# Attention's row sums: pairs of pairs added on GpSimd ahead of TensorE's products with ones

## The chip, the cores and the metric

The kernel runs on one core of a Trainium2 chip. The metric is the device time of one execution in microseconds (us): 4136.28 us, the median of 3 runs (4135.94 to 4138.05). In what follows PE is TensorE, PEld its weight loads, DVE VectorE, ACT ScalarE, POOL GpSimd and SP SyncE.

## The reference, cut to what matters

The program is a causal attention block with ALiBi (16 heads of 32 columns, 4096 rows, 512 columns in all) beside a mixture-of-experts block (32 experts, 4 a row, and a shared expert). The change touches attention alone, and the loading of the raw weights `wo`:

```python
xn = _layernorm(x, axis=-1)
q, k, v = heads(xn @ wq + bq), heads(xn @ wk + bk), heads(xn @ wv + bv)
scores = jnp.einsum('bhqd,bhkd->bhqk', q, k) / jnp.sqrt(jnp.float32(hd))
scores = scores + (bias + causal)[None]
attn = jax.nn.softmax(scores, axis=-1)
out = jnp.einsum('bhqk,bhkd->bhqd', attn, v)
x = x + (out.transpose(0, 2, 1, 3).reshape(B, S, D) @ wo + bo) + _L0_ffn_ref(xn, ...)
```

The softmax needs, for each query row, the sum over all keys of exp(score - maximum). How this sum is formed is what changes.

## The kernel before, in words

The stages run one after the other: projections, routing, the shared expert, attention, the output product, the experts. Attention lies between about 1297 and 3568 us of the span.

**Units.** A head is cut into NB = 8 units of 512 query columns, j = 0 to 7 (unit number u = 8 x head + j). The keys come in tiles of 128, and two key tiles make a *pair*. Unit j has 2j + 2 pairs, so a head has 72 pairs and the program 1152. For each pair PE forms two score tiles with the keys on the partitions (`score` steps, L922, into the three PSUM tiles `ps_b`; on the diagonal a mask product follows, L926). ACT takes the exponential of each into `ex` (L735), a ring of P_SLOTS = 8 pairs. In between, PE forms the scores of later units the other way round (`max` steps, L900, into the three `ps_a`), from which DVE takes the row maxima (L791) that the exponentials will need.

**Bursts.** Every two pairs PE does a `burst` (L934 and on), placed three pairs behind the scores it reads. It multiplies the four exponential tiles with the values (L942): each product gives 32 rows, so four lie side by side in the array and make one *round*, and each of them is two records of the trace (x8 for a round). For the sums POOL adds the two exponential tiles of each pair into the tile `both` (L769), a ring of 8; then PE multiplies `both` with a matrix of ones (L948), also 32 rows a product, four products a round, summing into `ps_s`. One `both` tile is one product. The unsummed pairs are gathered until there are SUMS = 4, so the sums come in every second burst and at the end of a unit. Unit 0 has no adds: its four exponential tiles go straight into one round (L952). Rounds in units 0 to 7: 1, 1, 2, 2, 3, 3, 4, 4, together 20 a head. In units 2 to 7 the last pair lies on the diagonal and only its last 256 columns are computed.

**Ends of units.** After a unit's last burst ACT copies `ps_o` and `ps_s` out (L743, L744; a plan step `out`). A later `comb` step folds the four groups of 32 rows on PE (L963), and DVE divides (L814, L818). In the trace the L743 row marks the end of a unit.

**The order.** `attention_plan` writes one list of steps, and each engine walks through the same list and takes its own steps; semaphores do the rest. `max` steps are spread at an even rate over the pairs, except that in the last two heads they are used up early, so that the last unit has none. Each queue is strictly in order of the list. What PE waits for before a burst: the exponentials (`b_free`), and with sums `both_done`, POOL's counter of adds. What ACT and POOL wait for before they reuse a slot: `v_done`, the counter of finished bursts, at the burst that sums the pair.

**wo.** After unit 2's `comb` SP loads the raw output weights into the tile `raw_wo` of attention's own memory; around unit 8 ACT rounds them (`wo_hi`) and POOL takes the remainder (L760, `wo_lo`). Near the end SP loads attention's rows from DRAM into `kept["att"]` for the output stage.

Of the kernel before, what the change touches and what calls it, by code (L numbers as in the profile page):

```python
# [6 lines left out]
ALU = mybir.AluOpType  # L7
# [520 lines left out]
GROUP = 2  # L528
SUMS = 4
BEHIND = 3  # L530
# [5 lines left out]
def first_column(j, kt):  # L536

    return 2 * P if j > 1 and kt >= TB * j + 2 else 0


def attention_plan():
# [46 lines left out]
    windows, outs, combs, loads, unsummed = [], [], [], [], []  # L588
    burst_of = {}

    def burst():
        nonlocal n_v
        u, first, p0, n = windows.pop(0)
        unsummed.extend(range(first, first + n))
        sums = 0
        if len(unsummed) == SUMS or p0 + n == 2 * (u % NB) + 2:
            sums = len(unsummed)
            for waiting in unsummed:
                burst_of[waiting] = n_v
            unsummed.clear()  # L600
        plan.append(("burst", u, n_v, first, p0, n, sums))
# [42 lines left out]
    return plan, numbers, burst_of  # L644


def attention_phase(nc, t, kept):


    ctx, sb, ps, sem = open_scope(nc)  # L650
    plan, numbers, burst_of = attention_plan()
    R_MAX = 3 * HD + 2
    R_ALL = R_MAX + 2
    LOADS = 16 * 8
    with ctx:
# [3 lines left out]
        ex = sb("at_ex", [P, P_SLOTS, 2, BLK])  # L659
        both = sb("at_both", [P, P_SLOTS, BLK])  # L660
        part_max = sb("at_part_max", [P, TB, S // MAXW])
# [16 lines left out]

        raw_wo = sb("at_raw_wo", [P, KC, D])
        wo, table = kept["wo"], kept["table"]  # L680
        wo_loaded = sem("at_wo_loaded")
        wo_hi = sem("at_wo_hi")
# [20 lines left out]

        def pairs_added(pair):

            h, p = divmod(pair, NB * (NB + 1))
            return h * (NB * (NB + 1) - 2) + max(0, p - 2)

        def wait_taken(eng, pair):

            if pair >= P_SLOTS:
                eng.wait_ge(v_done, burst_of[pair - P_SLOTS] + 1)

        def wait_piece(eng, h, c):
# [8 lines left out]
        with nc.Block() as block:  # L723
            @block.scalar
            def _(act):
                act.dma_start(mask_f[:, :], t["masks"]).then_inc(masks_loaded, 16)
                for step in plan:
                    if step[0] == "score":
                        _, u, b, kt, c0 = step
                        pair = b // 2  # L730
                        act.wait_ge(b_done, b + 1)
                        if b % 2 == 0:

                            wait_taken(act, pair)
                        act.activation(ex[:, pair % P_SLOTS, b % 2, c0:], ps_b[b % 3][:, c0:],  # L735
                                       ACT.Exp).then_inc(b_free, 1)
                    if step[0] == "out":
                        _, u, n_v = step

                        act.wait_ge(v_done, n_v + 1)  # L740
                        if u >= 2:
                            act.wait_ge(a_done, numbers["comb", u - 2] + 1)
                        act.activation(o_sb[:, u % 2], ps_o[:, :], ACT.Copy).then_inc(o_free, 1)  # L743
                        act.activation(s_sb[:, u % 2], ps_s[:, :], ACT.Copy).then_inc(o_free, 1)  # L744
                        if u == NB:
                            act.wait_ge(wo_loaded, 16)
                            act.activation(wo[:, 0], raw_wo[:, :, :], ACT.Copy).then_inc(wo_hi, 1)
                        if u % NB == NB - 1:
                            act.sem_inc(head_done, 1)

            @block.gpsimd
            def _(pool):

                pool.memset(as_f32(q[1][3 * HD:R_ALL, :]), 1.0).then_inc(ones_done, 1)  # L754
                pool.wait_ge(ones_done, 1)
                pool.memset(ones[:, :], 1.0).then_inc(ones_done, 1)
                for step in plan:
                    if step == ("comb", NB):
                        pool.wait_ge(wo_hi, 1)
                        pool.tensor_tensor(wo[:, 1], raw_wo[:, :, :], as_f32(wo[:, 0]), ALU.subtract).then_inc(wo_lo, 1)  # L760
                    if step[0] == "score" and step[2] % 2 == 1:
                        _, u, b, kt, c0 = step
                        pair = b // 2
                        s = pair % P_SLOTS
                        if u % NB == 0:
                            continue
                        pool.wait_ge(b_free, b + 1)
                        wait_taken(pool, pair)
                        pool.tensor_tensor(both[:, s, c0:], ex[:, s, 0, c0:], ex[:, s, 1, c0:],  # L769
                                           ALU.add).then_inc(both_done, 1)  # L770

            @block.vector
# [49 lines left out]
            def _(sp):  # L822
# [20 lines left out]
                for step in plan:  # L843
# [41 lines left out]
            def _(pe):  # L885
# [4 lines left out]
                for step in plan:  # L890
# [38 lines left out]
                    if step[0] == "burst":  # L929
# [896 lines left out]
```

## Time and profile before

| | us |
|---|---|
| median of 3 runs | 4136.28 |
| the profiled execution | 4138.65 |
| its span, first to last instruction | 4136.9 |
| PE busy | 3854.3 (93%) |
| DVE busy | 2452.7 (59%) |
| POOL busy | 1994.5 (48%) |
| ACT busy | 1766.3 (43%) |
| POOL's adds L769 in attention, 1120 | 1363.6 |
| PE's products L948, 2240 records | 334.8 |
| PE's products L942, 4608 records | 612.5 |

Busy time is the union of an engine's instructions. Matmuls overlap one another, so the length of one record (about 592 ns for L948) is not what it costs; the distance between starts is. The granted clock was 1.00 of full speed in all of attention.

### The profile page before, as it was taken

The page shows a single profiled execution, that of the slowest core. Times are in us where ns is not written, and L with a number is a line of the kernel's source. Part 1 is how long each engine was busy: PE and PEld are TensorE (multiplying, and loading weights), DVE is VectorE, ACT ScalarE, POOL GpSimd, SP SyncE. Part 2 cuts the span into 40 slices and gives each one's busy share as a digit, 9 for nine tenths or more (in the row PEclk, how much of TensorE's full clock was granted, in tenths as well). Part 3 has the DMA queues.
Part 4 walks back from the last instruction along what each step waited for, and adds up shares of the span by engine and source line. Part 5 has one row for each costly group of instructions (what it writes and reads, how often), then busy time and mean ns, then how long its engine had stood idle before and what let it go on. Part 6 is the DMA issues. An engine that isn't in the chain of part 4 may idle for free. (4 is left out here: it accounts for less than half of the span.)

```text
span 4136.9 us, 65840 instructions
## 1 busy us (share of the span) xinstructions
PE 3854.3 (93%) x23012; PEld 2412.2 (58%) x23012; DVE 2452.7 (59%) x4402; ACT 1766.3 (43%) x3188; POOL 1994.5 (48%) x2047
## 2 busy tenths in 40 slices
PE   5998299999976999999999999999999999889998
PEld 4766188888863444444444444444444444579998
DVE  6775622222235667667676676776676666356665
ACT  1110200000002555555555555555555555346664
POOL 4452555400002665565566555655655565315554
PEclk9999599999997999999999999999999999999999
DMA  4666411111103011111111110111111110378887
GB/s 165 246 223 236 134 42 42 41 42 44 44 31 86 11 37 28 32 31 33 28 31 36 29 32 27 37 28 32 31 33 31 29 36 5 135 232 225 228 231 170
DMA packets 228892, 332.11 MB, mean 80 GB/s; under 512 B 40704, under 2 KB 124032, under 8 KB 226560
## 3 DMA queue, kind: packets, MB, share of 16 engines
q1 hardware_dynamic: 197296, 273.22, 20.3%
q0 software_dynamic: 18432, 33.67, 4.6%
q10 hardware_dynamic: 12896, 21.70, 1.6%
q8 instruction: 162, 2.65, 0.3%
q14 instruction: 106, 0.87, 0.1%
HBM read 210.33 MB, written 118.16 MB: 79 GB/s over the span
## 5 line engine op out<-in xcount | busy, mean ns | idle before, releaser
L769 POOL TENSOR_TENSOR at_both<-at_ex 128x512 f32<-128x512 f32 x1120 | 1363.6, 1233 | 963.7 <-ACT at_ex L735 960.8
L791 DVE TENSOR_REDUCE at_part_max<-at_ps_a 128x1 f32<-128x512 f32 (+3 forms) x2304 | 1358.5, 638 | 566.4 <-PE at_ps_a L900 501.5
L735 ACT ACTIVATE at_ex<-at_ps_b 128x512 f32<-128x512 f32 (+1 forms) x2304 | 1206.7, 586 | 811.2 <-PE at_ps_b L922 535.8
L900 PE MATMUL at_ps_a<-at_k,at_q 98*128 98x512 f32 (+3 forms) x2304 | 948.0, 413 | 62.9 <-DVE at_max_row L808 31.4
L922 PE MATMUL at_ps_b<-at_q,at_k 100*128 100x512 f32 (+1 forms) x2304 | 986.6, 432 | 19.7 <-DMA at_q<-at_max_row 9.0
L922 PEld LDWEIGHTS at_ps_b<-at_q,at_k 100*128 100x128 f32 x2304 | 439.3, 191 | 504.2 <-issue 288.1
L942 PE MATMUL at_ps_o<-at_ex,at_v 128*32 128x512 f32 (+1 forms) x4608 | 612.5, 587 | 0.4 <-POOL at_both L769 0.4
L900 PEld LDWEIGHTS at_ps_a<-at_k,at_q 98*128 98x128 f32 x2304 | 447.9, 194 | 181.7 <-DVE at_part_max L791 40.1
L1295 PE MATMUL sh_ps_h<-sh_fT,kept_shared_in 128*128 128x512 f32 x2112 | 495.9, 391 | 22.5 <-DMA sh_fT<-scratch_fT_part 22.5
L1295 PEld LDWEIGHTS sh_ps_h<-sh_fT,kept_shared_in 128*128 128x128 f32 x2112 | 398.3, 189 | 106.7 <-DMA sh_fT<-scratch_fT_part 23.4
L1247 DVE TENSOR_TENSOR sh_hid<-sh_ps_h,sh_gate 128x512 f32<-128x512 f32 x88 | 60.8, 691 | 540.1 <-ACT sh_gate L1228 540.1
L1228 ACT ACTIVATE sh_gate<-sh_ps_h 128x512 f32<-128x512 f32 x88 | 52.6, 598 | 667.3 <-PE sh_ps_h L1295 667.3
L948 PE MATMUL at_ps_s<-at_both,at_ones 128*32 128x512 f32 x2240 | 334.8, 574 | 0.0
L1582 PE MATMUL ex_ps_h<-ex_xT,ex_w_in 128*128 128x256 f32 (+1 forms) x2304 | 283.8, 283 | 15.2 <-DVE ex_hid L1535 11.3
L1582 PEld LDWEIGHTS ex_ps_h<-ex_xT,ex_w_in 128*128 128x128 f32 (+1 forms) x2304 | 279.0, 181 | 21.1 <-DVE ex_hid L1535 14.1
L1307 PE MATMUL sh_ps_y<-kept_shared_out,sh_hid_part 128*128 128x512 f32 x1056 | 253.7, 389 | 0.0
L1307 PEld LDWEIGHTS sh_ps_y<-kept_shared_out,sh_hid_part 128*128 128x128 f32 x1056 | 198.2, 188 | 41.4 <-DVE sh_hid_part L1253 0.3
L754 POOL MEMSET at_q<- 4x4096 f32 x1 | 3.5, 3506 | 411.3 <-POOLq L1167 411.3
L814 DVE RECIPROCAL at_inv<-at_ps_a 128x128 f32<-128x128 f32 x128 | 122.5, 957 | 127.0 <-PE at_ps_a L963 127.0
L1417 POOL DMA_INDIRECT out_x<-ex_y,ex_to x64 | 103.5, 1618 | 183.0 <-ACT ex_y L1483 173.2
L948 PEld LDWEIGHTS at_ps_s<-at_both,at_ones 128*32 128x32 f32 x2240 | 82.9, 110 | 176.8 <-issue 168.1
L509 PE MATMUL pr_ps_m<-pr_xT,kept_w_qkv 128*128 128x512 f32 x768 | 185.9, 398 | 0.0
(161 smaller groups left out, 3675.5 us busy)
## 6 DMA issues: line engine op xcount, KB each, us to landing
at_q<-scratch_q_part SPq DMA_DIRECT2D x384, 64.0 KB
at_k<-scratch_k_part SPq DMA_DIRECT2D x384, 64.0 KB
kept_raw_in<-in_w_gate SPq DMA_DIRECT2D x32, 704.0 KB, 5.0
kept_raw_in<-in_w_up SPq DMA_DIRECT2D x32, 704.0 KB, 6.8
scratch_fT_part<-pr_fT SPq DMA_DIRECT2D x8, 2048.0 KB, 17.6
scratch_q_part<-pr_qk_part SPq DMA_DIRECT2D x16, 1024.0 KB, 5.3
scratch_k_part<-pr_qk_part SPq DMA_DIRECT2D x16, 1024.0 KB, 8.3
sh_fT<-scratch_fT_part SPq DMA_DIRECT2D x8, 2048.0 KB, 8.7
```

The lines of the kernel that those rows point to most:

```text
L509: mm = pe.matmul(ps_m[m % 3][:, :], *args, start=(c == 0 and n == 0), stop=(c == KC - 1 and n == 2))
L735: act.activation(ex[:, pair % P_SLOTS, b % 2, c0:], ps_b[b % 3][:, c0:], ACT.Exp).then_inc(b_free, 1)
L769: pool.tensor_tensor(both[:, s, c0:], ex[:, s, 0, c0:], ex[:, s, 1, c0:], ALU.add).then_inc(both_done, 1)
L791: dve.reduce_max(part_max[:, i % TB, k0 // MAXW:k0 // MAXW + 1], ps_a[a % A_SLOTS][:, 0:width], AX.X).then_inc(a_free, 1)
L814: dve.reciprocal(inv[:, u % 2], ps_a[a % A_SLOTS][:, P:2 * P]).then_inc(inv_done, 1)
L900: mm = pe.matmul(bank[:, 0:width], q[g][0:R_MAX, i * P:(i + 1) * P], k[g][0:R_MAX, k0:k0 + width], start=True, stop=not diagonal)
L922: mm = pe.matmul(ps_b[b % 3][:, c0:], k[g][0:R_ALL, kt * P:(kt + 1) * P], q[g][0:R_ALL, j * BLK + c0:(j + 1) * BLK], start=True, stop=r < 0)
L942: mm = pe.matmul(ps_o[y * HD:(y + 1) * HD, c0:], v[g][:, kt, :], ex[:, s, kt % 2, c0:], start=kt < TB, stop=kt >= TB * j)
L948: mm = pe.matmul(ps_s[y * HD:(y + 1) * HD, c0:], ones[:, :], both[:, s, c0:], start=p < TB, stop=p >= 2 * j + 2 - TB)
L1295: mm = pe.matmul(ps_h[n % 2][:, g], w_in[:, j, g, c, f * P:(f + 1) * P], fT[:, s, i, c], start=c == 0 and x == 0, stop=c == KC - 1 and x == 2)
L1307: mm = pe.matmul(ps_y[:, k], hid_part[:, n % 2, i, k * P:(k + 1) * P], w_out[:, j, f], start=f == 0 and x == 0, stop=f == FC - 1 and x == 2)
L1582: mm = pe.matmul(ps_h[n % 2][0:FP[f], g], w_in[:, i, b, g, c, f * P:f * P + FP[f]], xT[:, a, c], start=c == 0 and m == 0, stop=c == KC - 1 ...
```

## The change: what it does

`sum_tiles(j)` cuts the 2j + 2 pairs of a unit into a multiple of four *sum tiles*. A tile is one pair, or two neighbouring pairs, the doubled ones first. Units 0 to 7 have 0, 0, 2, 4, 2, 4, 6, 8 doubled tiles, 26 a head, and 4, 4, 4, 4, 8, 8, 8, 8 tiles (unit 0 as before). For a doubled tile POOL adds each pair as before and then the second sum onto the first, in place in `both`; this second-level add waits for the pair's own add through `both_done`. PE's rounds become 1, 1, 1, 1, 2, 2, 2, 2, together 12 a head. `both` grows to 16 slots. A burst sums as soon as four tiles are complete. A slot of `ex` is free when its values are multiplied and its first-level add is done (so ACT waits for both counters); a slot of `both` when its sum is multiplied. `raw_wo` is now the first half of `kept["att"]`, and SP waits for `wo_lo` before it loads attention's rows there.

```diff
+def sum_tiles(j):
+
+    n = 2 * j + 2
+    tiles = -(-n // (2 * TB)) * TB
+    fours = n - tiles if n > tiles else 0
+    return [(2 * i, 2 * i + 1) for i in range(fours)] + [(p,) for p in range(2 * fours, n)]
...
-        unsummed.extend(range(first, first + n))
-        sums = 0
-        if len(unsummed) == SUMS or p0 + n == 2 * (u % NB) + 2:
-            sums = len(unsummed)
-            for waiting in unsummed:
-                burst_of[waiting] = n_v
-            unsummed.clear()
-        plan.append(("burst", u, n_v, first, p0, n, sums))
+        if p0 == 0:
+            unsummed.extend(enumerate(sum_tiles(u % NB)))
+        for waiting in range(first, first + n):
+            values_of[waiting] = n_v
+        sums = []
+        while unsummed and max(p for _, tile in unsummed[:TB] for p in tile) < p0 + n:
+            sums += unsummed[:TB]
+            del unsummed[:TB]
+        for _, tile in sums:
+            for p in tile:
+                sums_of[first - p0 + p] = n_v
+        plan.append(("burst", u, n_v, first, p0, n, tuple(sums)))
...
-        both = sb("at_both", [P, P_SLOTS, BLK])
+        both = sb("at_both", [P, Q_SLOTS, BLK])
...
-        raw_wo = sb("at_raw_wo", [P, KC, D])
         wo, table = kept["wo"], kept["table"]
+        raw_wo = kept["att"][:, 0]
...
-                        if b % 2 == 0:
-
-                            wait_taken(act, pair)
+                        if b % 2 == 0 and pair >= P_SLOTS:
+
+                            act.wait_ge(v_done, values_of[pair - P_SLOTS] + 1)
+                            if pair - P_SLOTS in added:
+                                act.wait_ge(both_done, added[pair - P_SLOTS][0])
...
                         pool.wait_ge(b_free, b + 1)
-                        wait_taken(pool, pair)
-                        pool.tensor_tensor(both[:, s, c0:], ex[:, s, 0, c0:], ex[:, s, 1, c0:],
+                        if pair >= Q_SLOTS and pair - Q_SLOTS in added:
+                            pool.wait_ge(v_done, sums_of[pair - Q_SLOTS] + 1)
+                        pool.tensor_tensor(both[:, d, c0:], ex[:, s, 0, c0:], ex[:, s, 1, c0:],
                                            ALU.add).then_inc(both_done, 1)
+                        if added[pair][1] > added[pair][0]:
+
+                            pool.wait_ge(both_done, added[pair][0])
+                            one = (pair - 1) % Q_SLOTS
+                            pool.tensor_tensor(both[:, one, c0:], both[:, one, c0:], both[:, d, c0:],
+                                               ALU.add).then_inc(both_done, 1)
...
                     if step == ("comb", N_U - 2):
 
                         att_rows = t["att_v"].rearrange("(c p) (b n) -> b p c n", p=P, n=BLK)
+                        sp.wait_ge(wo_lo, 1)
...
                         if j > 0 and sums:
 
-                            pe.wait_ge(both_done, pairs_added(pair + n))
+                            pe.wait_ge(both_done, added[pair - p0 + sums[-1][1][-1]][1])
```

PE's order before, in unit 7 of a head, from the burst of pairs 2 and 3 to that of pairs 4 and 5 (`at_ps_o` are the values, `at_ps_s` the sums, L922 scores, L900 maxima):

```order
692 L942 MATMUL at_ps_o<-at_ex,at_v 32x512 x4
693 L948 MATMUL at_ps_s<-at_both,at_ones 32x512 x4
694 L922 MATMUL at_ps_b<-at_q,at_k 128x512
695 L900 MATMUL at_ps_a<-at_k,at_q 128x512
696 L922 MATMUL at_ps_b<-at_q,at_k 128x512
697 L900 MATMUL at_ps_a<-at_k,at_q 128x512
698 L904 MATMUL at_ps_a<-at_mask_q,at_ident_b 128x128
699 L922 MATMUL at_ps_b<-at_q,at_k 128x512
700 L900 MATMUL at_ps_a<-at_k,at_q 128x512
701 L922 MATMUL at_ps_b<-at_q,at_k 128x512
702 L900 MATMUL at_ps_a<-at_k,at_q 128x512
703 L942 MATMUL at_ps_o<-at_ex,at_v 32x512 x4
```

The same stretch after (L965 values, L945 scores, L923 maxima):

```order
685 L965 MATMUL at_ps_o<-at_ex,at_v 32x512 x4
686 L945 MATMUL at_ps_b<-at_q,at_k 128x512
687 L923 MATMUL at_ps_a<-at_k,at_q 128x512
688 L945 MATMUL at_ps_b<-at_q,at_k 128x512
689 L923 MATMUL at_ps_a<-at_k,at_q 128x512
690 L927 MATMUL at_ps_a<-at_mask_q,at_ident_b 128x128
691 L945 MATMUL at_ps_b<-at_q,at_k 128x512
692 L923 MATMUL at_ps_a<-at_k,at_q 128x512
693 L945 MATMUL at_ps_b<-at_q,at_k 128x512
694 L923 MATMUL at_ps_a<-at_k,at_q 128x512
695 L965 MATMUL at_ps_o<-at_ex,at_v 32x512 x4
```

The round of sums behind the burst of pairs 2 and 3 is gone; nothing else moved. In unit 7 the rounds behind pairs 2, 3 and 10, 11 go, and those behind 6, 7 and 14, 15 stay.

POOL's order before, the last adds of unit 5 and units 6 and 7 of the last head:

```order
339 L769 TENSOR_TENSOR at_both<-at_ex 128x256 [waits at_v_done,at_b_free]
340 L769 TENSOR_TENSOR at_both<-at_ex 128x512 [waits at_v_done,at_b_free] x13
341 L769 TENSOR_TENSOR at_both<-at_ex 128x256 [waits at_v_done,at_b_free]
342 L769 TENSOR_TENSOR at_both<-at_ex 128x512 [waits at_v_done,at_b_free] x15
343 L769 TENSOR_TENSOR at_both<-at_ex 128x256 [waits at_v_done,at_b_free]
```

POOL's order after, the end of the last unit, pairs 6 to 15 (L785 adds within a pair, L791 the second level):

```order
1131 L791 TENSOR_TENSOR at_both<-at_both 128x512 [waits at_both_done]
1132 L785 TENSOR_TENSOR at_both<-at_ex 128x512 [waits at_v_done,at_b_free] x2
1133 L791 TENSOR_TENSOR at_both<-at_both 128x512 [waits at_both_done]
1134 L785 TENSOR_TENSOR at_both<-at_ex 128x512 [waits at_v_done,at_b_free] x2
1135 L791 TENSOR_TENSOR at_both<-at_both 128x512 [waits at_both_done]
1136 L785 TENSOR_TENSOR at_both<-at_ex 128x512 [waits at_v_done,at_b_free] x2
1137 L791 TENSOR_TENSOR at_both<-at_both 128x512 [waits at_both_done]
1138 L785 TENSOR_TENSOR at_both<-at_ex 128x512 [waits at_v_done,at_b_free] x2
1139 L791 TENSOR_TENSOR at_both<-at_both 128x512 [waits at_both_done]
1140 L785 TENSOR_TENSOR at_both<-at_ex 128x512 [waits at_v_done,at_b_free]
1141 L785 TENSOR_TENSOR at_both<-at_ex 128x256 [waits at_v_done,at_b_free]
1142 L791 TENSOR_TENSOR at_both<-at_both 128x256 [waits at_both_done]
```

Behind every second pair there now stands a second-level add; a unit 7 has 24 adds and not 16, a unit 6 has 20 and not 14.

## Rows read from the trace of the kernel before

**Rows 1.** Busy time by engine: attention, and one head's length; columns in the first row.

```profile
core 0: us, PE busy (x) PEld busy (x) DVE busy (x) ACT busy (x) POOL busy (x), PEclk, DMA share, GB/s
...
1297.00:3568.00 2271.00, 2236.64 (x14724) 1058.60 (x14723) 1557.39 (x2893) 1333.50 (x2561) 1368.08 (x1121) 1.00 0.11 30
...
2290.00:2431.70 141.70, 140.26 (x927) 66.51 (x926) 98.85 (x184) 83.26 (x160) 85.23 (x70) 1.00 0.12 31
```

**Rows 2.** The tile `at_both`: times, ns min/median/max, first and last start.

```profile
L769 POOL TENSOR_TENSOR at_both<-at_ex x1120: 721/1279/1298, 1302.1 to 3559.1; 128x512 f32<-128x512 f32 x187
```

**Rows 3.** Timeline of PE, head 7's last unit, and the last burst: start, length, us.

```profile
2411.51 1.06 PE L942 MATMUL at_ps_o<-at_ex,at_v 128*32 128x512 f32 x8
...
2413.36 0.50 PE L922 MATMUL at_ps_b<-at_q,at_k 100*128 100x512 f32 x1
...
2415.54 1.06 PE L942 MATMUL at_ps_o<-at_ex,at_v 128*32 128x512 f32 x8
...
2416.53 0.50 PE L922 MATMUL at_ps_b<-at_q,at_k 100*128 100x512 f32 x1
...
2418.68 1.07 PE L942 MATMUL at_ps_o<-at_ex,at_v 128*32 128x512 f32 x8
...
2434.13 1.05 PE L942 MATMUL at_ps_o<-at_ex,at_v 128*32 128x512 f32 x8
...
3560.00 1.05 PE L942 MATMUL at_ps_o<-at_ex,at_v 128*32 128x512 f32 x8 [0.37 <-POOL at_both L769]
```

**Rows 4.** Timeline of ACT: copies of `ps_o`, each the end of a unit.

```profile
2294.40 0.60 ACT L743 ACTIVATE at_o<-at_ps_o 128x512 f32<-128x512 f32 x1 [1.83 <-PE at_ps_s L948]
...
2377.75 0.60 ACT L743 ACTIVATE at_o<-at_ps_o 128x512 f32<-128x512 f32 x1 [1.47 <-PE at_ps_s L948]
...
2405.21 0.60 ACT L743 ACTIVATE at_o<-at_ps_o 128x512 f32<-128x512 f32 x1 [1.46 <-PE at_ps_s L948]
...
2436.12 0.60 ACT L743 ACTIVATE at_o<-at_ps_o 128x512 f32<-128x512 f32 x1 [1.82 <-PE at_ps_s L948]
...
3561.98 0.60 ACT L743 ACTIVATE at_o<-at_ps_o 128x512 f32<-128x512 f32 x1 [2.93 <-PE at_ps_s L948]
```

**Rows 5.** Timeline of POOL, the same unit and the last two.

```profile
2399.65 1.28 POOL L769 TENSOR_TENSOR at_both<-at_ex 128x512 f32<-128x512 f32 x1 [1.11 <-ACT at_ex L735]
...
2402.78 2.51 POOL L769 TENSOR_TENSOR at_both<-at_ex 128x512 f32<-128x512 f32 x2 [1.85 <-ACT at_ex L735]
...
2407.36 2.52 POOL L769 TENSOR_TENSOR at_both<-at_ex 128x512 f32<-128x512 f32 x2 [2.07 <-ACT at_ex L735]
...
2410.71 2.56 POOL L769 TENSOR_TENSOR at_both<-at_ex 128x512 f32<-128x512 f32 x2 [0.83 <-ACT at_ex L735]
...
2415.06 2.53 POOL L769 TENSOR_TENSOR at_both<-at_ex 128x512 f32<-128x512 f32 x2 [1.79 <-ACT at_ex L735]
...
3515.97 2.51 POOL L769 TENSOR_TENSOR at_both<-at_ex 128x512 f32<-128x512 f32 x2 [1.96 <-ACT at_ex L735]
...
3559.13 0.73 POOL L769 TENSOR_TENSOR at_both<-at_ex 128x256 f32<-128x256 f32 x1 [0.64 <-ACT at_ex L735]
```

**Rows 6.** Timeline of POOL in the projection stage.

```profile
122.70 1.70 POOL L196 TENSOR_TENSOR pr_base<-pr_x,pr_xn 128x512 f32<-128x512 f32 x1
...
124.47 1.28 POOL L198 TENSOR_TENSOR pr_base<-pr_base,kept_bo 128x512 f32<-128x512 f32 x1
```

**Rows 7.** The same adds as a group, over the whole span.

```profile
L196 POOL TENSOR_TENSOR pr_base<-pr_x,pr_xn 128x512 f32<-128x512 f32 x32 | 56.9, 1778 | 8.2 <-DVE pr_xn L384 8.2
```

**Rows 8.** POOL's waits over the span: total us, times, longest.

```profile
POOL scratch_slot_token L1214 <- issue: 31.9, 96, 3.0
...
POOL scratch_slot_token L1214 <- POOL sh_tok L1209: 28.3, 32, 1.0
```

**Rows 9.** Waits of weight loads in the head of rows 1.

```profile
PEld at_ps_b L922 <- ACT at_ex L735: 9.6, 14, 0.8
...
PEld at_ps_a L900 <- DVE at_part_max L791: 2.2, 7, 0.5
```

More of the change, by code:

```diff
@@ L528 @@
 GROUP = 2
-SUMS = 4
+Q_SLOTS = 16
 BEHIND = 3
@@ L588, in attention_plan @@
     windows, outs, combs, loads, unsummed = [], [], [], [], []
-    burst_of = {}
+    values_of, sums_of = {}, {}
     def burst():
@@ L643, in attention_plan @@
             n += 1
-    return plan, numbers, burst_of
+    added, n, pair = {}, 0, 0
+    for u in range(N_U):
+        tile_of = {p: tile for tile in sum_tiles(u % NB) for p in tile}
+        for p in range(2 * (u % NB) + 2):
+            if u % NB > 0:
+                n += 1
+                first_level = n
+                if len(tile_of[p]) == 2 and p == tile_of[p][1]:
+                    n += 1
+                added[pair] = (first_level, n)
+            pair += 1
+    return plan, numbers, values_of, sums_of, added
 def attention_phase(nc, t, kept):
     ctx, sb, ps, sem = open_scope(nc)
-    plan, numbers, burst_of = attention_plan()
+    plan, numbers, values_of, sums_of, added = attention_plan()
     R_MAX = 3 * HD + 2
@@ L702, in attention_phase @@
         z_stored = [sem(f"at_z_stored{i}") for i in range(2)]
[L704 to L712, printed above, removed]
         def wait_piece(eng, h, c):
@@ L746, in _ @@
                             act.wait_ge(wo_loaded, 16)
-                            act.activation(wo[:, 0], raw_wo[:, :, :], ACT.Copy).then_inc(wo_hi, 1)
+                            act.activation(wo[:, 0], raw_wo, ACT.Copy).then_inc(wo_hi, 1)
                         if u % NB == NB - 1:
@@ L759, in _ @@
                         pool.wait_ge(wo_hi, 1)
-                        pool.tensor_tensor(wo[:, 1], raw_wo[:, :, :], as_f32(wo[:, 0]), ALU.subtract).then_inc(wo_lo, 1)
+                        pool.tensor_tensor(wo[:, 1], raw_wo, as_f32(wo[:, 0]), ALU.subtract).then_inc(wo_lo, 1)
                     if step[0] == "score" and step[2] % 2 == 1:
                         _, u, b, kt, c0 = step
-                        pair = b // 2
-                        s = pair % P_SLOTS
+                        pair, p = b // 2, kt // 2
+                        s, d = pair % P_SLOTS, pair % Q_SLOTS
                         if u % NB == 0:
@@ L865, in _ @@
                     if step == ("comb", 2):
-                        sp.dma_start(raw_wo[:, :, :], t["wo"].rearrange("(c p) n -> p c n", p=P)).then_inc(wo_loaded, 16)
+                        sp.dma_start(raw_wo, t["wo"].rearrange("(c p) n -> p c n", p=P)).then_inc(wo_loaded, 16)
                         with nc.allow_non_contiguous_dma(reason="64 KB, once"):
@@ L943, in _ @@
                                                start=kt < TB, stop=kt >= TB * j)
-                        for p in range(p0 + n - sums, p0 + n):
-                            s, y = (pair + p - p0) % P_SLOTS, p % TB
+                        for i, tile in sums:
+                            one, y = pair - p0 + tile[0], i % TB
                             if j > 0:
-                                c0 = first_column(j, 2 * p)
-                                mm = pe.matmul(ps_s[y * HD:(y + 1) * HD, c0:], ones[:, :], both[:, s, c0:],
-                                               start=p < TB, stop=p >= 2 * j + 2 - TB)
-                            else:
-                                for y in (2 * p, 2 * p + 1):
-                                    mm = pe.matmul(ps_s[y * HD:(y + 1) * HD, :], ones[:, :], ex[:, s, y % 2],
+                                c0 = first_column(j, 2 * tile[0])
+                                mm = pe.matmul(ps_s[y * HD:(y + 1) * HD, c0:], ones[:, :], both[:, one % Q_SLOTS, c0:],
+                                               start=i < TB, stop=i >= len(sum_tiles(j)) - TB)
+                            else:
+                                for y in (2 * tile[0], 2 * tile[0] + 1):
+                                    mm = pe.matmul(ps_s[y * HD:(y + 1) * HD, :], ones[:, :], ex[:, one % P_SLOTS, y % 2],
                                                    start=True, stop=True)
```

## The prediction, made before the changed kernel ran

> **What bounds the kernel now.** First the busy time by stretch [rows 1]: in attention PE is busy 2236.6 of 2271 us at full clock, DVE 69%, POOL 60%, ACT 59%; in one head, 140.3 of 141.7 us. Then PE's timeline in a late unit [rows 3], to see if the full row means full work: from one burst start to the next there are no holes, and the scores start behind the burst without one. Then who waits: the adds on POOL sit idle for ACT most of the time (the leading numbers in brackets in [rows 5]), ACT's copies wait for PE's sums [rows 4], and the weight loads' waits for ACT and DVE are 9.6 and 2.2 us of a head [rows 9], mostly beside running matmuls. So attention is paced by PE, and a round of products taken away should come back in full as long as POOL delivers in time. POOL's reserve is 141.7 - 85.2 = 56.5 us a head; the change spends most of it, so POOL's place in time decides the rest.
>
> One rule speaks against this reading. The Trainium skill (page "Trainium Kernel Development and Optimization", section "Performance Expectations") calls matmul busy time a bad metric, because matmuls are pipelined, and looks at the busy share of weight loads. That share here is 66.5 of 141.7 us, 47% [rows 1]; by it PE would be far from its limit and the rounds removed could turn into waiting. That is the second rival below.
>
> **What goes: 8 rounds a head.** A burst with sums takes 2413.36 - 2411.51 = 1.85 us from its first product to the next score, one without 2416.53 - 2415.54 = 0.99 us [rows 3]. A round of sums costs 0.86 us. 20 - 12 = 8 rounds in 16 heads: 128 x 0.86 = 110.1 us. The products' own lengths (592 ns) overlap and are not used.
>
> **What comes: 26 adds a head on POOL, 416 in all.** The full add is 1279 ns at the median and never above 1298 [rows 2]; two in a row take 2.52 us [rows 5], so the next starts 1.24 us after the first. The half-wide one takes 0.73 (start to start I take 0.70). A second-level add waits for the add just before it. The nearest row is the pair L196, L198 in another stage: same engine, shape and kind, the second in place on the first's result, with a wait on its semaphore. 122.70 + 1.70 = 124.40, and the second starts at 124.47 [rows 6]: a gap of 0.07 us, and it takes 1.28. So a second-level add starts 1.28 + 0.07 = 1.35 us after its predecessor, and adds 1.35 us to POOL's queue. Sum for a head: 64 full and 6 half first adds, 79.4 + 4.2 = 83.6 us; 24 full and 2 half second adds, 32.4 + 1.6 = 34.0; together 117.6. PE's head becomes 2436.12 - 2294.40 = 141.72 [rows 4] less 6.88, 134.8 us. On the average POOL keeps up (87%). By unit it is close: unit 6 takes PE 27.46 - 1.72 = 25.7 us and POOL 24.9; unit 7 takes PE 30.91 - 1.72 = 29.2 us and POOL 29.6.
>
> **Does a burst wait for POOL?** Unit 7, moved by the rounds gone before each point (counted from the unit's start: one behind pair 0, one behind pair 6, one behind pair 14). Pair 3's exponentials are there at 2407.36 - 0.86 = 2406.50 [rows 5]. From here POOL has no pause until pair 7 is done, since pairs 5 and 7 arrive at 2409.85 and 2413.34, before their turn: first adds of 3 to 6 take 4 x 1.24, the second adds behind 3 and 5 take 2 x 1.35, then 1.35 and 1.28 for pair 7. Done at 2406.50 + 10.29 = 2416.79. PE comes to the burst that sums them at 2418.68 - 1.72 = 2416.96 [rows 3]; POOL's end reaches PE in 0.14 us (3559.13 + 0.73 to 3560.00 [rows 3, 5]). Left: 0.03 us. The unit's last sums: POOL goes on without pause through pairs 8 to 15, 12.73 us to pair 15's start at 2429.48, then 0.80 + 0.73, done at 2431.01; PE asks at 2434.13 - 2.58 = 2431.55. Left: 0.40 us. So in heads 0 to 14 the sums are just in time, and I charge 1 us for all misses together. ACT's new wait (for the first-level add of eight pairs before) is then never last: POOL is at most 3 us late there, while eight pairs are over 14 us. The queue behind it is the next exponentials, which PE's scores wait for.
>
> The Trainium skill (page "Perfetto Trace Analysis", section "GPSIMD Engine Instruction") says to time POOL by start-to-start spacing, as I did. By the reported 1279 ns, pair 7 would be done 0.16 us later and the unit's end 0.6 us; the stalls would be 0.1 to 0.3 us a head, some 3 us in all and not 1.
>
> **The tail.** The last unit has no maxima left, so PE runs faster there and POOL does not. From pair 3 of the last head's unit 6, at 3515.97 [rows 5], POOL never pauses: 10 full and one half first adds and 5 second adds, 12.4 + 0.7 + 6.75 = 19.85; unit 7 has 15 x 1.24 + 7 x 1.35 + 0.80 + 0.73 = 29.58. Done at 3565.40. Then 0.14, and 1.98 us from the last burst's start to the copy (3560.00 to 3561.98 [rows 3, 4]): 3567.5. Without POOL the four rounds gone in these units would bring the copy to 3561.98 - 3.44 = 3558.5. Loss: 9.0 us.
>
> **The rest.** `ex` slots come free earlier or at the same burst, and `both` has 16 slots: nothing waits. With fewer rounds two bursts without sums follow each other (bursts of pairs 2, 3 and 4, 5 in unit 7), which takes away breath in which DVE and ACT caught up. Bounds: nothing, and all of the waits of rows 9 once more, 11.8 us a head or 189 us in all. DVE has 98.9 us of work and ACT 83.3 in the new 134.8 [rows 1], and most of those waits lie beside matmuls; I take 2 us. `raw_wo` in another tile moves nothing in time; its rounding on ACT and POOL is unchanged, and SP's wait for `wo_lo` comes some 118 units after the event. Later stages start when attention ends and do the same work.
>
> **Sum.** -110.1 + 9.0 + 1 + 2 = -98 us. Profiled execution 4138.65, so 4040.6; the median of the runs stands 2.4 us below that execution: 4038 us.
>
> **Rivals.**
> 1. *The wait for its own add is long; slower than before.* Second-level adds wait for POOL's own completion. Elsewhere POOL waits 28.3 / 32 = 0.88 us between its copy and the DMA that needs it [rows 8], against 0.33 us (31.9 / 96) where it waits for nothing. With 0.88 in place of 0.07, the 14 second-level adds of units 6 and 7 cost 11.3 us, of which the reserve there (54.9 - 54.5, and 0.4) takes 0.9: 10.4 us in each of 15 heads, 156, and 9 + 11.3 + 3 at the end and elsewhere. 4136.3 - 110 + 156 + 23 = 4205 us. It turns slower from a gap of about 0.5 us more than 0.07. Against it: L196 to L198 is the same kind of pair, and the other ends in a DMA.
> 2. *PE's round was partly cover.* Waits for ACT or DVE take half of each removed round: 128 x 0.43 = 55 us back, 4093 us. For it: rows 9 and the 47% above. Against: no holes in [rows 3], DVE and ACT under 75% of the new head.
> 3. *Adds in place collide with DVE.* L196 takes 1778 ns in the mean [rows 7], for a form that takes 1279 in attention. If only the second-level adds do: 14 x 0.50 - 0.9 = 6.1 us a head, 92 in all, and 9 + 7 + 3: the whole gain goes, 4137 us. If all adds did: 88 x 1.77 + 8 x 1.0 + 1.8 = 165.6 us a head, 24 more than now, about 4520. Against: L198 in place took 1.28, and 1120 adds stayed under 1.30 with DVE at 69%.
> 4. *The tail is not paid,* or only in part, since PE's own start of that stretch moves: 4029 us. It lies in the forecast's own range.
>
> **Chances.** Forecast, with 4 in it: 0.74. Rival 2: 0.12. Rival 1: 0.06. Rival 3: 0.05 for its small form, 0.03 for its large one. 0.2% (8 us) is what a measurement of this kernel can tell from no change. Faster by more: 0.74 + 0.12 and 0.01 of the mixed cases, 0.87; within: 0.05; slower: 0.08. The range runs from 4028 (all 110 us) to 4068 (a quarter of each round lost, or 2 us a head of waits on POOL).
>
> **What would show it.** L948's successor (L971) with 1408 records and not 2240, and the burst without sums still 0.99 us. POOL's second-level adds 1.28 us long, 0.07 us behind the first. Heads of 134.8 to 135.3 us, unit 7 at 29.2 and unit 6 at 25.7. At the end POOL busy without pause for some 49 us and PE waiting for `at_both` in the last units, attention ending about 98 us earlier. PE waiting for `at_both` in each unit 7 by over 1 us would speak for rivals 1 or 3; long waits for `at_ex` or `at_part_max` for rival 2. The prediction is wrong if a head takes over 137 us.

## The result, and the profile after

The changed kernel took 4043.24 us (median of 4 runs, 4042.09 to 4047.94) where the kernel before took 4136.59: a ratio of 0.9775, 95% interval 0.9764 to 0.9787. That is 93 us less; forecast were 98. A second series gave 4043.16 and 0.9776 (0.9762 to 0.9789). The profiled execution took 4042.67 us and its span 4040.9, 96.0 less than the span before; the medians differ by less, since the profiled execution of the kernel before was 2 us longer than its median and that of the changed kernel was not.

The page's first line and three groups of the kernel after (busy us, mean ns, then idle time ahead of them):

```profile
PE 3749.4 (93%) x22180; PEld 2387.3 (59%) x22180; DVE 2453.5 (61%) x4402; ACT 1766.6 (44%) x3188; POOL 2501.1 (62%) x2463
...
L785 POOL TENSOR_TENSOR at_both<-at_ex 128x512 f32<-128x512 f32 x1120 | 1365.6, 1235 | 335.7 <-ACT at_ex L750 334.7
...
L791 POOL TENSOR_TENSOR at_both<-at_both 128x512 f32<-128x512 f32 (+1 forms) x416 | 515.2, 1238 | 32.6
...
L971 PE MATMUL at_ps_s<-at_both,at_ones 128*32 128x512 f32 (+1 forms) x1408 | 223.9, 577 | 0.0
```

PE has lost 105 us of busy time, POOL gained 507. The sums' products are 1408 records where there were 2240. The adds within a pair are what they were [rows 2]; the second-level adds take 1238 ns in the mean, the half-wide ones among them, and the idle time before them, 32.6 us for 416, is the gap behind the add they wait for: 0.078 us each.

ACT's timeline after, the copies that end a unit; first the very first of them, then those that end unit 7 of head 6 and units 5, 6, 7 of head 7, then those of the last two units:

```profile
1303.45 0.60 ACT L758 ACTIVATE at_o<-at_ps_o 128x512 f32<-128x512 f32 x1 [1.48 <-PE at_ps_s L975]
...
2246.45 0.60 ACT L758 ACTIVATE at_o<-at_ps_o 128x512 f32<-128x512 f32 x1 [1.82 <-PE at_ps_s L971]
...
2326.44 0.60 ACT L758 ACTIVATE at_o<-at_ps_o 128x512 f32<-128x512 f32 x1 [1.47 <-PE at_ps_s L971]
...
2352.46 0.60 ACT L758 ACTIVATE at_o<-at_ps_o 128x512 f32<-128x512 f32 x1 [1.49 <-PE at_ps_s L971]
...
2381.67 0.60 ACT L758 ACTIVATE at_o<-at_ps_o 128x512 f32<-128x512 f32 x1 [1.82 <-PE at_ps_s L971]
...
3433.79 0.60 ACT L758 ACTIVATE at_o<-at_ps_o 128x512 f32<-128x512 f32 x1 [1.92 <-PE at_ps_s L971]
...
3464.79 0.60 ACT L758 ACTIVATE at_o<-at_ps_o 128x512 f32<-128x512 f32 x1 [7.09 <-PE at_ps_s L971]
```

Before, the first copy and the last but one were (the last is at 3561.98 [rows 4]):

```profile
1305.55 0.60 ACT L743 ACTIVATE at_o<-at_ps_o 128x512 f32<-128x512 f32 x1 [1.48 <-PE at_ps_s L952]
...
3538.62 0.60 ACT L743 ACTIVATE at_o<-at_ps_o 128x512 f32<-128x512 f32 x1 [0.97 <-PE at_ps_s L948]
```

A head takes 2381.67 - 2246.45 = 135.22 us, where it took 141.72 [rows 4]. Unit 7 takes 29.21 (30.91 before), unit 6 takes 26.02 (27.46 before). And the very last unit takes 31.00 us, longer than any other, although it has no maxima left. Before it took 23.36. From the first such copy to the last attention takes 3464.79 - 1303.45 = 2161.34 us, against 3561.98 - 1305.55 = 2256.43: 95.1 us less. The stages ahead of it and behind it make up the other 0.9 us of the two profiles.

### The profile page after: what moved, and what is told of

The parts are those of the page before. It is cut to its first block and busy times, and to the rows that moved or that the text cites. A ratio compares the mean times of both kernels' runs of the same rounds, so it can differ in the third digit from the quotient of the medians.

```text
span 4040.9 us, 64425 instructions
## 1 busy us (share of the span) xinstructions
PE 3749.4 (93%) x22180; PEld 2387.3 (59%) x22180; DVE 2453.5 (61%) x4402; ACT 1766.6 (44%) x3188; POOL 2501.1 (62%) x2463
## 5 line engine op out<-in xcount | busy, mean ns | idle before, releaser
L785 POOL TENSOR_TENSOR at_both<-at_ex 128x512 f32<-128x512 f32 x1120 | 1365.6, 1235 | 335.7 <-ACT at_ex L750 334.7
L923 PE MATMUL at_ps_a<-at_k,at_q 98*128 98x512 f32 (+3 forms) x2304 | 948.8, 414 | 62.9 <-DVE at_max_row L830 31.5
L945 PE MATMUL at_ps_b<-at_q,at_k 100*128 100x512 f32 (+1 forms) x2304 | 987.7, 432 | 19.7 <-DMA at_q<-at_max_row 7.9
L945 PEld LDWEIGHTS at_ps_b<-at_q,at_k 100*128 100x128 f32 x2304 | 440.0, 191 | 505.8 <-ACT at_ex L750 258.1
L965 PE MATMUL at_ps_o<-at_ex,at_v 128*32 128x512 f32 (+1 forms) x4608 | 613.3, 587 | 9.9 <-POOL at_both L791 6.8
L923 PEld LDWEIGHTS at_ps_a<-at_k,at_q 98*128 98x128 f32 x2304 | 448.0, 194 | 181.8 <-DVE at_part_max L813 40.2
L791 POOL TENSOR_TENSOR at_both<-at_both 128x512 f32<-128x512 f32 (+1 forms) x416 | 515.2, 1238 | 32.6
L971 PE MATMUL at_ps_s<-at_both,at_ones 128*32 128x512 f32 (+1 forms) x1408 | 223.9, 577 | 0.0
```

What stands on the lines that cost most here:

```text
L785: pool.tensor_tensor(both[:, d, c0:], ex[:, s, 0, c0:], ex[:, s, 1, c0:], ALU.add).then_inc(both_done, 1)
L791: pool.tensor_tensor(both[:, one, c0:], both[:, one, c0:], both[:, d, c0:], ALU.add).then_inc(both_done, 1)
L923: mm = pe.matmul(bank[:, 0:width], q[g][0:R_MAX, i * P:(i + 1) * P], k[g][0:R_MAX, k0:k0 + width], start=True, stop=not diagonal)
L945: mm = pe.matmul(ps_b[b % 3][:, c0:], k[g][0:R_ALL, kt * P:(kt + 1) * P], q[g][0:R_ALL, j * BLK + c0:(j + 1) * BLK], start=True, stop=r < 0)
```

## The experiments

Each ratio below is the time against that of the kernel before in the same series; there its medians were 4136.28, 4137.53 and 4136.88 us.

**The rounds alone.** POOL's second-level adds are left out, so the sums lack a part:

```diff
                 n += 1
                 first_level = n
-                if len(tile_of[p]) == 2 and p == tile_of[p][1]:
-                    n += 1
                 added[pair] = (first_level, n)
...
-                        act.activation(s_sb[:, u % 2], ps_s[:, :], ACT.Copy).then_inc(o_free, 1)
+                        act.activation(s_sb[:, u % 2], ps_s[:, :], ACT.Copy, bias=1.0).then_inc(o_free, 1)
```

> The 8 rounds a head are taken away, but POOL's second-level adds are left out, so the row sums miss the second pair of each doubled tile (1.0 is added to each sum on its way out of PSUM, so that none is zero; the output is not the reference's). Theory: each round was worth 0.855 us and POOL's queue costs all of the rest: 128 x 0.855 = 109.4 us less than before, less 2 us at most, 4027 to 4030 us; heads of 134.9 us, unit 6 of a head 25.75 us, last unit about 21.7 us. Rival (DVE and ACT take part of the round's cover): heads stay at 135.2 us and unit 6 at 26.0, 4032 us or more, whatever POOL does.

Measured: 4029.64 us, ratio 0.9741 (0.9727 to 0.9754). ACT's timeline, the first copy, the ends of units 5, 6, 7 of head 7 and of the last two units:

```profile
1307.24 0.60 ACT L756 ACTIVATE at_o<-at_ps_o 128x512 f32<-128x512 f32 x1 [1.48 <-PE at_ps_s L973]
...
2328.70 0.60 ACT L756 ACTIVATE at_o<-at_ps_o 128x512 f32<-128x512 f32 x1 [1.46 <-PE at_ps_s L969]
...
2354.48 0.60 ACT L756 ACTIVATE at_o<-at_ps_o 128x512 f32<-128x512 f32 x1 [1.49 <-PE at_ps_s L969]
...
2383.66 0.60 ACT L756 ACTIVATE at_o<-at_ps_o 128x512 f32<-128x512 f32 x1 [1.83 <-PE at_ps_s L969]
...
3432.75 0.60 ACT L756 ACTIVATE at_o<-at_ps_o 128x512 f32<-128x512 f32 x1 [1.00 <-PE at_ps_s L969]
...
3454.56 0.60 ACT L756 ACTIVATE at_o<-at_ps_o 128x512 f32<-128x512 f32 x1 [3.11 <-PE at_ps_s L969]
```

Unit 6 takes 25.78 us, unit 7 29.18, the last unit 21.81. From the first copy to the last it is 2147.3 us, 109.1 less than before (by the medians of the whole kernel 106.6: the stages outside attention differ by up to 7 us in sum between single profiles). The 128 rounds gave 0.852 us each, nearly all of the 0.855 to 0.86 read from the burst starts [rows 3]. So PE was the bound and no other engine took over; the rival of the lost cover falls. Against this run the changed kernel pays 14.0 us for POOL, and it pays them in two places: 3.7 us in heads 0 to 14, nearly all of it in unit 6 (0.23 us each, 0.24 in the head shown), and 10.3 us in the last two units (1.1 and 9.2).

**The last unit alone.** Only there the tiles are single pairs again:

```diff
-def sum_tiles(j):
+def sum_tiles(j, u):
 
     n = 2 * j + 2
     tiles = -(-n // (2 * TB)) * TB
     fours = n - tiles if n > tiles else 0
+    if u >= N_U - 1:
+        return [(p,) for p in range(n)]
```

> Only the very last unit (unit 7 of head 15) goes back to one pair a tile: 8 second-level adds fewer on POOL, 2 rounds more on PE. Theory: POOL's 29.6 us of adds set the last unit's 31.0 us; with 19.4 us of adds PE sets it again, 23.4 us and up to 1 us of lag from unit 6, and PE has no idle stretch that lowers its clock: 6 to 8 us less than the changed kernel, 4035 to 4037 us. Rival (the last unit is long for PE's lowered clock or the end's transfers, not for POOL's queue): the 2 rounds come on top, 4043 to 4045 us.

Measured: 4034.82 us, ratio 0.9754 (0.9741 to 0.9767), 8.3 us under the changed kernel. ACT's timeline, the last two units, and the busy times by stretch at the end (columns in the first row):

```profile
3433.78 0.60 ACT L760 ACTIVATE at_o<-at_ps_o 128x512 f32<-128x512 f32 x1 [1.90 <-PE at_ps_s L973]
...
3457.13 0.60 ACT L760 ACTIVATE at_o<-at_ps_o 128x512 f32<-128x512 f32 x1 [2.93 <-PE at_ps_s L973]
```

```profile
core 0: us, PE busy (x) PEld busy (x) DVE busy (x) ACT busy (x) POOL busy (x), PEclk, DMA share, GB/s
...
3435.00:3450.00 15.00, 13.70 (x92) 5.15 (x92) 1.25 (x2) 10.13 (x21) 11.90 (x11) 1.00 0.43 146
...
3450.00:3460.00 10.00, 7.17 (x65) 2.42 (x63) 0.99 (x2) 3.79 (x8) 4.28 (x4) 1.00 0.00 0
```

The last unit takes 23.35 us, as before the change, with two rounds more than the changed kernel has. PE's granted clock stays at 1.00. So the loss in the last unit came from POOL's queue: with a shorter queue neither the waits nor the lower clock behind them (shown further below) appear.

**A dose on POOL.** One more half-wide add behind each second-level add:

```diff
+                            pool.wait_ge(both_done, added[pair][0] + 1)
+                            half = both[:, d, 2 * P:]
+                            pool.tensor_tensor(half, half, half, ALU.add).then_inc(both_done, 1)
```

> The changed kernel with one more half-wide add on POOL behind each second-level add (its result is not used; it waits for the add before it, so it costs 0.80 us). 416 x 0.80 = 333 us more on POOL. Theory (a queue with 0.0 us of reserve in units 6 and 7): 14 x 0.80 = 11.2 us longer in each of 15 heads and 11 us at the end, some 4220 us, slower than the kernel before; heads of some 146.5 us. Rival (PE has slack and hides a good part of POOL's lateness, or POOL's average load of 138 us a head beside PE's 135 sets the time): 4043 + 16 x 3.5 = 4100 us or less.

Measured: 4230.31 us, ratio 1.0223 (1.0209 to 1.0237). POOL's timeline in a head, and ACT's ends of two heads:

```profile
2488.67 1.28 POOL L791 TENSOR_TENSOR at_both<-at_both 128x512 f32<-128x512 f32 x1
...
2490.02 0.61 POOL L795 TENSOR_TENSOR at_both<-at_both 128x256 f32<-128x256 f32 x1
...
2490.59 1.28 POOL L785 TENSOR_TENSOR at_both<-at_ex 128x512 f32<-128x512 f32 x1
```

```profile
2476.94 0.60 ACT L758 ACTIVATE at_o<-at_ps_o 128x512 f32<-128x512 f32 x1 [2.62 <-PE at_ps_s L974]
...
2624.13 0.60 ACT L758 ACTIVATE at_o<-at_ps_o 128x512 f32<-128x512 f32 x1 [2.54 <-PE at_ps_s L974]
```

A head takes 147.19 us, 12.0 more, where 14 x 0.80 = 11.2 were expected from units 6 and 7. The extra add shifts the queue by 2490.59 - 2488.67 - 1.24 = 0.68 us, not 0.80: with this price the expectation's sum is 9.5. In the head shown units 6 and 7 gave 7.5, and units 3 and 5, which now are late too, gave 4.4. The expected 4220 us came near for another reason than the one given.

Part of it is not POOL's queue but PE's clock. PE's timeline, the late burst of unit 5 in head 8 and the same burst in head 9, each with the score behind it, and the stretch of unit 5 in head 8 (columns as above):

```profile
2550.75 1.89 PE L968 MATMUL at_ps_o<-at_ex,at_v 128*32 128x512 f32 x8 [1.56 <-POOL at_both L795]
...
2697.95 1.06 PE L968 MATMUL at_ps_o<-at_ex,at_v 128*32 128x512 f32 x8 [1.56 <-POOL at_both L795]
```

```profile
2536.08:2561.44 25.36, 23.60 (x137) 10.79 (x138) 16.25 (x29) 13.46 (x27) 21.97 (x21) 0.93 0.09 25
```

In both heads PE waits 1.56 us for POOL. In head 8 its granted clock then is at the lower level (0.93 in the mean of the unit) and the burst takes 3.53 us to the next score (at 2554.28); in head 9 the clock is 1.00 throughout and it takes 1.86 (to 2699.81). Unit 5 is 25.36 us long in the one and 23.67 in the other. Over all of attention the clock is 0.97 here and 1.00 in the changed kernel. As an estimate: with the shortest lengths that units 3, 5, 6 and 7 show in heads 0 to 14 of this run (15.6, 23.7, 28.1 and 33.6 us) a head would take some 9 us more than in the changed kernel, so that at most the other 3 are the clock's.

This is the change's edge: the same edit with 0.7 us more for each second-level add costs 187 us more and is slower than no edit at all.

**Unit 6's first round.** On top of tail_plain:

```diff
+    if j == 6:
+        return [(0, 1), (2, 3), (4,), (5, 6), (7, 8), (9, 10), (11, 12), (13,)]
```

> tail_plain, and in unit 6 the first round of sums takes pairs (0,1), (2,3), 4, (5,6) and the second (7,8), (9,10), (11,12), 13: the same 6 second-level adds and 2 rounds, but one add fewer ahead of the burst of pairs 6 and 7. Theory: unit 6 is 26.02 us and not 25.79 for a wait of 0.2 us at that burst for the second-level add of pair 7; it goes, unit 6 takes 25.8 us, and the time falls by 14 x 0.22 = 3 us to 4031 to 4032 us. Rival (the 0.2 us lie in ACT's added wait or in the two idle microseconds around the row of maxima): unit 6 stays at 26.0 us, 4034 to 4035 us.

Measured: 4033.29 us (4031.1 to 4034.33), ratio 0.975 (0.9737 to 0.9764). The whole time, 1 us over what was expected, does not tell it from tail_plain; the profiles do. ACT's timeline, the ends of units 5 and 6 of head 7:

```profile
2326.62 0.60 ACT L762 ACTIVATE at_o<-at_ps_o 128x512 f32<-128x512 f32 x1 [1.47 <-PE at_ps_s L975]
...
2352.43 0.60 ACT L762 ACTIVATE at_o<-at_ps_o 128x512 f32<-128x512 f32 x1 [1.49 <-PE at_ps_s L975]
```

25.81 us and not 26.02: unit 6 has nearly the length that it has without second-level adds (25.78). The same holds in heads 0 to 13: 25.81 to 25.91 us here, 25.97 to 26.07 in tail_plain. From the first copy to the last attention takes 2151.5 us and in tail_plain 2153.7. So the 0.2 us were the wait at that burst.

**The memory part alone.** The kernel before with a ring of 16 slots for the pair sums, and the raw output weights in the tile of attention's rows:

```diff
-        both = sb("at_both", [P, P_SLOTS, BLK])
+        both = sb("at_both", [P, Q_SLOTS, BLK])
...
-        raw_wo = sb("at_raw_wo", [P, KC, D])
+        raw_wo = kept["att"][:, 0]
...
+                        sp.wait_ge(wo_lo, 1)
```

> The kernel before with only the memory part of the change: 16 slots for the pair sums, the raw output weights in the tile of attention's rows, and SP's wait for them. Theory: no change, 4134 to 4139 us. Rival (the place of the tiles gives or takes time, and the 109 us are not all the rounds'): off by more than 3 us.

Measured: 4137.55 us, ratio 1.0 (0.9991 to 1.0009). It costs and gives nothing.

**Later bursts.** `BEHIND = 3` becomes `BEHIND = 4` in the changed kernel.

> The changed kernel with every burst four pairs behind its scores and not three (BEHIND = 4): POOL has 1.8 us more before PE asks. Theory: the waits of unit 6 go (14 x 0.22 = 3 us less), and the last unit, bound by POOL's queue of 29.6 us, stays as long as it is: 4039 to 4042 us. Rival (the later bursts fill the ring of 8 pairs of exponentials, so that ACT and the scores wait): slower than the changed kernel, over 4046 us.

Measured: 4026.54 us, ratio 0.9735 (0.9722 to 0.9748), some 13 us better than I expected. Ends of units 5, 6 and 7 in a head by ACT's timeline, and then PE's wait for the row of maxima (total us, times, longest) between 1500 and 3300 us, first in this kernel, then in the changed one:

```profile
2322.30 0.60 ACT L758 ACTIVATE at_o<-at_ps_o 128x512 f32<-128x512 f32 x1 [1.47 <-PE at_ps_s L971]
...
2347.62 0.60 ACT L758 ACTIVATE at_o<-at_ps_o 128x512 f32<-128x512 f32 x1 [1.42 <-PE at_ps_s L971]
...
2376.39 0.60 ACT L758 ACTIVATE at_o<-at_ps_o 128x512 f32<-128x512 f32 x1 [1.51 <-PE at_ps_s L971]
```

```profile
PE at_ps_b L945 <- DMA at_q<-at_max_row: 0.9, 1, 0.9
```

```profile
PE at_ps_b L945 <- DMA at_q<-at_max_row: 7.4, 15, 0.9
```

Unit 6 takes 25.32 us, less than without any second-level add, and a head 134.2. So there was a wait in it that had nothing to do with POOL: the first score of unit 7 stood some 0.47 us for the DMA that brings the row of maxima. With a burst ahead of that score the wait is gone from the view. I had also expected the last unit to stay at 31.0 us; it takes 28.66.

**The same on the kernel before.**

> The kernel before with BEHIND = 4 alone. In the trace of before, the first score of unit 7 waits some 0.47 us in each head for the DMA of the row of maxima; the trace of behind4 shows that wait once and not 15 times. Theory 1 (the later burst fills that wait, and POOL's lateness was 0.22 us of the 1.02 us that behind4 gained in a head): 0.8 us a head less, 4123 to 4126 us. Theory 2 (nearly all of it was POOL's lateness): within 3 us of before.

Measured: 4127.68 us, ratio 0.9977 (0.9967 to 0.9986). ACT's timeline, the ends of two unit 7s, one head apart:

```profile
2290.35 0.60 ACT L743 ACTIVATE at_o<-at_ps_o 128x512 f32<-128x512 f32 x1 [1.52 <-PE at_ps_s L948]
...
2431.32 0.60 ACT L743 ACTIVATE at_o<-at_ps_o 128x512 f32<-128x512 f32 x1 [1.52 <-PE at_ps_s L948]
```

A head takes 140.97 us, 0.75 less than before; in the changed kernel the same edit gave 1.02. The gain of the whole, 9.2 us, lies between the two theories and nearer to the first: in attention it is 10.9 us, and it was 16.4 in the changed kernel. So most of behind4's gain is this order, and 0.27 us a head is POOL's lateness, which agrees with the 0.24 above. The row's wait, 6.9 us in 13 heads before, is gone from PE's waits here and makes some 0.5 of the 0.75 us; where the rest comes from is open.

**Both edits.** `BEHIND = 4` and the last unit with single pairs.

> The two edits together: bursts four pairs behind, and the very last unit with one pair a tile. Theory: in behind4 the last unit still takes 28.7 us, set by POOL; with 19.4 us of adds it takes some 23.4, so 5 us less, 4021 to 4022 us. Rival (with bursts further behind the last bursts pile up behind the last score anyway): 4025 us or more.

Measured: 4017.57 us (4016.0 to 4020.18), ratio 0.9712 (0.9699 to 0.9726). The last unit takes 21.94 us, where I had expected 23.4: it too gains by the later bursts. This beats both kernels, by 119 and by 26 us.

**Five behind.**

> Bursts five pairs behind. The ring of exponentials holds 8 pairs, so ACT's pair n needs the burst of pair n - 8, which now comes one or two pairs earlier in the order only. Theory: ACT and the scores wait for free slots, slower than behind4_tail by over 5 us, 4027 us or more. Rival: the ring still does and nothing changes, 4019 to 4023 us.

Measured: 4019.86 us, ratio 0.9716 (0.9702 to 0.9729). I expected a loss of over 5 us; the ring of 8 pairs still does, and nothing is to be gained either.

The yardstick of the first series, the changed kernel once more:

> The changed kernel itself, on the same chip as the three others, as their yardstick. Both theories: 4043 us, 93 to 96 us under the kernel before.

Measured: 4043.16 us, ratio 0.9776, as forecast.

## Why the prediction was right, and where it was off

**PE is the bound, a round is worth 0.86 us.** Held: 109.1 us for 128 rounds when nothing else is in the way, 110.1 forecast. Rounds of four 32-row products come back nearly in full. The share of weight loads was 47% of a head. The Trainium skill (page "Trainium Kernel Development and Optimization", section "Performance Expectations") calls this share a good measure of how close a kernel is to roofline, and matmul busy time a bad one. As to what bounds this kernel, the runs side with the busy time, 99% of a head.

**A second-level add costs 1.35 us.** Held: POOL's timeline in unit 6 shows two first adds, 0.08 us behind them the second-level add, and the next first add 1.24 us after its start:

```profile
2335.01 2.52 POOL L785 TENSOR_TENSOR at_both<-at_ex 128x512 f32<-128x512 f32 x2
...
2337.61 1.28 POOL L791 TENSOR_TENSOR at_both<-at_both 128x512 f32<-128x512 f32 x1
...
2338.85 2.51 POOL L785 TENSOR_TENSOR at_both<-at_ex 128x512 f32<-128x512 f32 x2
```

A pair and its partner take 2338.85 - 2335.01 = 3.84 us, and 1.24 + 1.35 + 1.24 = 3.83 were forecast. The pair L196, L198 of another stage [rows 6] was the right row, the wait ahead of a DMA [rows 8] the wrong one, and so was the mean of L196 [rows 7].

**Sums just in time, 1 us for all misses.** The mechanism held, the size was off, since I walked through unit 7 alone. There the sums are just in time, as worked out: the unit takes 29.21 us and 29.19 were forecast, and PE's burst at 2365.10 starts 0.19 us after the add that it needs has ended, where one that waits starts 0.15 after. Unit 6, which has the same three second-level adds ahead of that burst, misses. PE's timeline there, the bursts of pairs 4, 5 and of 6, 7 and the scores behind them:

```profile
2335.74 1.06 PE L965 MATMUL at_ps_o<-at_ex,at_v 128*32 128x512 f32 x8
...
2336.74 0.50 PE L945 MATMUL at_ps_b<-at_q,at_k 100*128 100x512 f32 x1
...
2339.04 1.07 PE L965 MATMUL at_ps_o<-at_ex,at_v 128*32 128x512 f32 x8
...
2340.89 0.50 PE L945 MATMUL at_ps_b<-at_q,at_k 100*128 100x512 f32 x1
```

The second-level add of pair 7 starts at 2337.61 and takes 1.28, so it ends at 2338.89, and PE's burst starts at 2339.04, 0.15 us later: it waited for it. The bursts themselves cost what they did before: 1.00 us to the next score without sums, 1.85 with. The distance from burst to burst is 3.30 us, and 3.09 without second-level adds, in the first experiment:

```profile
2337.98 1.06 PE L963 MATMUL at_ps_o<-at_ex,at_v 128*32 128x512 f32 x8
...
2341.07 1.06 PE L963 MATMUL at_ps_o<-at_ex,at_v 128*32 128x512 f32 x8
```

That is the term that was mis-sized: 1 us forecast, 14.0 - 10.3 = 3.7 us measured. The view of waits names it once between 1500 and 3300 us (0.3 us), though it is there in every head: in the profile the matmul before ends, by its modelled end, only 0.1 us ahead of the burst. The distance of starts shows it. The sum by reported lengths, some 3 us, came nearer than mine, but by luck: it put the waits into unit 7, which has none, and left unit 6 out as well.

**The tail, 9.0 us.** Right in kind, 10.3 us measured. PE, POOL and the stretches there (columns as in the experiment on the last unit):

```profile
3447.09 1.94 PE L965 MATMUL at_ps_o<-at_ex,at_v 128*32 128x512 f32 x8 [2.90 <-POOL at_both L791]
...
3450.66 2.19 PE L945 MATMUL at_ps_b<-at_q,at_k 100*128 100x512 f32 x4
...
3461.95 1.06 PE L965 MATMUL at_ps_o<-at_ex,at_v 128*32 128x512 f32 x8 [3.68 <-POOL at_both L791]
```

```profile
3452.66 1.27 POOL L785 TENSOR_TENSOR at_both<-at_ex 128x512 f32<-128x512 f32 x1 [0.68 <-ACT at_ex L750]
...
3461.08 0.72 POOL L791 TENSOR_TENSOR at_both<-at_both 128x256 f32<-128x256 f32 x1
```

```profile
3440.00:3445.00 5.00, 3.75 (x16) 1.39 (x16) 0.00 (x0) 4.02 (x8) 4.92 (x5) 1.00 0.69 214
...
3445.00:3450.00 5.00, 2.91 (x16) 0.69 (x16) 0.00 (x0) 0.11 (x1) 4.84 (x5) 0.58 0.56 215
...
3460.00:3465.00 5.00, 2.77 (x16) 0.63 (x16) 0.00 (x0) 0.21 (x1) 1.73 (x3) 0.79 0.00 0
```

PE sits idle 2.90 and 3.68 us for POOL, and behind these waits its granted clock is half: 0.58 and 0.79 in stretches of 5 us that hold both levels, 1.2 and 2.4 GHz. (The Trainium skill, page "TensorE: Matmul & The Clock Gate", section "Part 1: The HAM clock gate", has PE fall to the lower level when it is idle; the trace agrees.) The burst with sums at 3447.09 takes 3.57 us to the next score and not 1.85. The scores come late, so POOL, which I took as never pausing, pauses 0.68 us ahead of 3452.66; but for that its queue, from 3411.74 to 3461.80, took the 49.4 us worked out. And the last burst takes 3464.79 - 3461.95 = 2.84 us to ACT's copy and not 1.98. Together 1.5 us, against the 1.3 by which the term was short: the forecast of the tail left out what a wait does to the engine that waits.

**The rest, 2 us** for crowding by DVE and ACT: at most 1.0, the 110.1 - 109.1 above. **Layout and `wo_lo` at nothing:** held, ratio 1.0.

**The sum.** -109.1 + 10.3 + 3.7 = -95.1 us in attention; forecast -110.1 + 9.0 + 1 + 2 = -98. The rounds with the rest came out 1 us better than forecast and POOL's price 4 us worse, so the errors offset one another in part.

**ACT's added wait is never last.** Held. Between 1500 and 3300 us the view of waits does put 21 waits of ACT, 13.5 us in all, to POOL's adds (7.3 us in 13 of them to L785, 6.2 us in 8 to L791). One of them, on PE and on ACT:

```profile
2346.00 0.50 PE L945 MATMUL at_ps_b<-at_q,at_k 100*128 100x512 f32 x1 [0.45 <-DMA at_q<-at_max_row]
```

```profile
2346.54 1.08 ACT L750 ACTIVATE at_ex<-at_ps_b 128x512 f32<-128x512 f32 x2 [0.76 <-POOL at_both L791]
```

The score that ACT needs starts at 2346.00, and ACT follows 0.54 us behind it, which is also the median for scores that ACT waits for in the kernel before; nowhere in this stretch does ACT follow by more than 0.77 us, before or after. The name behind the arrow is that of the semaphore event that came last, and here it cost nothing. What the row does show is the wait ahead of the score for the row of maxima, 0.45 us. It stood in the trace of before as well (13 such waits of PE, 6.9 us), and I did not read it.

**Rivals.** The wait for POOL's own add was 0.08 us and not 0.88; the dose shows that the rival's mechanism is real and that its sum was too small. It worked out 4205 us for 0.81 us more on each second-level add, and 0.68 us more gave 4230: it counted units 6 and 7 only, while units 3 and 5 go late too, and it had nothing for PE's lower clock. Rival 2 falls with the 109.1 us. The collision with DVE (rival 3) did not come: the 1120 first adds take 1282 ns at the median, 1279 before, and the full second-level adds 1.28 us. Rival 4 falls too: the tail was paid.

## What to carry to other kernels

Work moved from the bounding engine to another comes back in full only while the other is in time at every point where it is asked; the average load (86% of a head here) says little, so walk its queue through each kind of stage, not only through the one that looks tightest. Look at the end apart: where the bounding engine runs out of filler, the helper becomes the bound, and there the old form may be better. Being late costs more than the wait, as the dose shows. And how far a consumer stands behind its producers is a cheap knob, worth 0.75 us a head even in the kernel before, where no sum was late but at the very end.

## What the runs showed of the hardware that I had not expected

A wait of 2.9 us on PE cost twice: the matmuls behind it ran at the lower of the two clock levels for a burst, 3.57 us and not 1.85. A shorter wait can do it too, and need not: in the dose, the same wait of 1.56 us at the same burst was followed by the lower clock in head 8 (3.53 us) and by the full one in head 9 (1.86). On POOL, an add that waits for the result of the add just before starts 0.08 us behind its end, 1.36 us behind its start where the next independent one starts after 1.24; the half-wide add in place takes 0.61 us when both of its inputs are the same columns (the dose), and 0.72 to 0.73 otherwise.
